# Engine orders from ten rehearsals ranked by latest start, the retention's decay moved into its keys, and the context sum moved into PSUM

### What does this kernel compute?

```python
x = x + 0.5 * L0_ffn(layernorm(x))     # FP4 block quantization, gate/up/down of width 704     (f0)
x = x + L0_attn(layernorm(x))          # retention in blocks of 128 rows                       (a0)
x = x + 0.5 * L0_ffn(layernorm(x))     #                                                       (f0)
x = x + 0.5 * L1_ffn(layernorm(x))     # soft mixture: 8 experts x 128 slots, MLP of width 1024 (f1)
x = x + L1_attn(layernorm(x))          # causal softmax attention, 16 heads of 16, LoRA         (a1)
x = x + 0.5 * L1_ffn(layernorm(x))     #                                                       (f1)

# L0_attn, with decays[i, j] = 0.99 ** (i - j) for j <= i within a block of 128 rows
v = x @ Wv * (1.0 - DECAY)
k, q = sigmoid(x @ Wk + bk), sigmoid(x @ Wq + bq)
a = einsum('bntd,bnsd->bnts', q, k) * decays
y = einsum('bnts,bnsv->bntv', a, v)
kv_blk = einsum('bntd,bntv->bndv', k, v * decays[T_BLK - 1, :, None])
kv = einsum('nm,bmdv->bndv', block_decays, shifted(kv_blk))
y = y + einsum('bntd,bndv->bntv', q, kv) * decays[:, :1]
return y @ Wo

# L1_ffn
logits = einsum('bsd,etd->bset', rms_norm(x), rms_norm(slot_embeds))
slots = einsum('bsd,bset->betd', xn, softmax(logits, axis=experts))
out = einsum('bnd,bsn->bsd', gelu(slots @ w1) @ w2, softmax(logits, axis=all slots))
```

### Which lines change?

It alters five things.

1. The rehearsal is played ten times. After each, `latest` walks the graph of what was done backwards and finds for each piece how much time lay behind its start; the next rehearsal breaks ties by that instead of by nominal time, and the order with the shortest rehearsed end is kept. A rehearsal that gets stuck ends the series.
2. The prices change: VectorE and GpSimd operations that touch only SBUF exclude one another in the rehearsal (`port`), and fixed costs, rates and signal delays are new.
3. In the retention the decay factor sits in the keys' scale (`C_KB`) instead of in a second, decayed copy of the values. `vf`, its GpSimd operations and half of `v` go; VectorE makes the low half of `v` from PSUM, and the cast of the score tile moves from ScalarE to VectorE.
4. In the attention the sum of the two context parts is written to PSUM (`cs`, in bank 3) instead of SBUF, and the bank is given free later.
5. The mixture layer's normalized rows get a buffer of their own (`xn`) instead of sharing `u` with the exponentials, and the waits change to match.

```diff
--- before.py
+++ after.py
@@ -20,7 +20,7 @@
 BETA = DECAY ** P
-C_ID, C_MASK, C_VB, C_OUT, C_BF = 0, 128, 256, 257, 258
+C_ID, C_MASK, C_KB, C_OUT, C_BF = 0, 128, 256, 257, 258
 C_ALL = C_BF + 288
@@ -123,7 +123,7 @@
     c[:, C_MASK:C_MASK + P] = np.where(i[:, None] <= i[None, :], AS / (QS * QS) * DECAY ** (-i[:, None]), 0.0)
-    c[:, C_VB] = DECAY * DECAY ** (P - 1 - i)
+    c[:, C_KB] = QS * DECAY * DECAY ** (P - 1 - i)
     c[:, C_OUT] = DECAY ** i / (YS * WS)
@@ -183,21 +183,23 @@
 
-    def note(self, cost, table=None, columns=0.0):
-        self.notes.append(["op", cost, table, None, 0, columns])
+    def note(self, cost, table=None, columns=0.0, port=False):
+        self.notes.append(["op", cost, table, None, 0, columns, port])
         return self
...
 
-    def each(self, out, rate):
+    def each(self, out, rate=1.0):
         n = 1
...
 
-    def vec(self, out, rate=1.05):
-        return self.note(150 + self.each(out, 1.85) if self.kind == "pool" else 75 + 1.15 * self.each(out, rate))
+    def vec(self, out, rate=1.04, port=False):
+        if self.kind == "pool":
+            return self.note(290 + self.each(out, 1.65), port=True)
+        return self.note(130 + self.each(out, rate), port=port)
 
@@ -208,26 +210,30 @@
     def activation(self, out, src, func, scale=1.0, bias=0.0, accum_out=None):
-        plain = func in (mybir.ActivationFunctionType.Copy, mybir.ActivationFunctionType.Relu)
-        return self.note((150 if accum_out is None else 330) + self.each(out, 0.853), None if plain else func)
+        plain = func in (mybir.ActivationFunctionType.Copy, mybir.ActivationFunctionType.Identity, mybir.ActivationFunctionType.Abs)
+        rows = sum(not isinstance(z, (int, float)) for z in (scale, bias))
+        return self.note((155 if accum_out is None else 345) + 100 * rows + self.each(out, 0.87), None if plain else func)
+
+    def far(self, *aps):
+        return any(z.name == "psum" for z in aps)
 
     def tensor_copy(self, out, src):
-        return self.vec(out, 0.75)
+        return self.vec(out, 0.53 if not self.far(out, src) else 1.04, not self.far(out, src))
 
     def tensor_tensor(self, out, l, r, op):
-        return self.note(630) if op == mybir.AluOpType.pow else self.vec(out)
-
-    def tensor_scalar(self, out, *args):
-        return self.note(150 + self.each(out, 3.75)) if self.kind == "pool" else self.vec(out, 0.55)
-
-    def scalar_tensor_tensor(self, out, *args):
-        return self.vec(out)
+        return self.note(900, port=True) if op == mybir.AluOpType.pow else self.vec(out, port=not self.far(out, l, r))
+
+    def tensor_scalar(self, out, src, *args):
+        return self.note(150 + self.each(out, 3.75)) if self.kind == "pool" else self.vec(out, 0.55, not self.far(out, src))
+
+    def scalar_tensor_tensor(self, out, l, c, r, *args):
+        return self.vec(out, port=not self.far(out, l, r))
 
...
     def reciprocal(self, out, *args):
-        return self.vec(out, 6.2)
+        return self.vec(out, 6.4)
 
@@ -242,14 +248,15 @@
 
-LAG = {"pe": 200.0, "act": 160.0, "dve": 120.0, "pool": 110.0, "sp": 2200.0}
+LAG = {"pe": 200.0, "act": 130.0, "dve": 110.0, "pool": 100.0, "sp": 2200.0}
+ROUNDS = 10
 
...
     def __init__(self, at, gen, notes):
-        self.at, self.gen, self.notes = at, gen, notes
+        self.at, self.gen, self.notes, self.n = at, gen, notes, 0
         self.then = next(gen, None)
@@ -261,9 +268,55 @@
         self.piece = list(self.notes)
+        self.n += 1
 
...
 def rehearse(programs, sems):
+
+    late, best = None, None
+    for _ in range(ROUNDS):
+        order, end, late = rehearsal(programs, sems, late)
+        if late is None:
+            break
+        if best is None or end < best[1]:
+            best = order, end
+    return best
+
+
+def latest(done, end):
+
+    users, last = {}, {}
+    for i, (key, work, needs) in enumerate(done):
+        if key[:2] in last:
+            users.setdefault(last[key[:2]], []).append((i, 0.0))
+        last[key[:2]] = i
+        for j, offset in needs:
+            if j != i:
+                users.setdefault(j, []).append((i, offset))
+    sources, left, room = {}, [len(users.get(i, ())) for i in range(len(done))], [0.0] * len(done)
+    for j, those in users.items():
+        for i, offset in those:
+            sources.setdefault(i, []).append((j, offset))
+    clock = {key[0]: 0.0 for key, _, _ in done}
+    ready = {en: [] for en in clock}
+    for i, n in enumerate(left):
+        if not n:
+            ready[done[i][0][0]].append(i)
+    out = {}
+    while len(out) < len(done):
+        t, _, en, i = min((max(clock[en], room[i]), -i, en, i) for en in ready for i in ready[en])
+        ready[en].remove(i)
+        clock[en] = t + done[i][1]
+        out[done[i][0]] = end - clock[en]
+        for j, offset in sources.get(i, ()):
+            room[j] = max(room[j], clock[en] - offset)
+            left[j] -= 1
+            if not left[j]:
+                ready[done[j][0][0]].append(j)
+    return out
+
+
+def rehearsal(programs, sems, late):
 
@@ -272,7 +325,12 @@
         order[en], clock[en] = [], 0.0
-    came = {k: [] for k in sems}
+    came, maker, done = {k: [] for k in sems}, {k: [] for k in sems}, []
+    port = {"dve": 0.0, "pool": 0.0}
+
+    def due(en, part):
+        return part.due if late is None else late.get((en, part.at, part.n), part.due)
+
     active = {}
@@ -323,17 +381,25 @@
                 t = start(en, part)
-                if t is not None and (best is None or (t, part.due) < best[0]):
-                    best = ((t, part.due), en, part)
+                if t is not None and (best is None or (t, due(en, part)) < best[0]):
+                    best = ((t, due(en, part)), en, part)
         if best is None:
...
         (t, _), en, part = best
+        began, needs, me, work = t, [], len(done), 0.0
         signals = []
...
             if n[0] == "wait":
-                t = t + 60 if n[1] == "dve" else max(t, came[n[1]][n[2] - 1])
+                if n[1] == "dve":
+                    t += 30
+                else:
+                    t = max(t, came[n[1]][n[2] - 1])
+                    needs.append((maker[n[1]][n[2] - 1], work - 130.0))
             elif n[0] == "take":
                 held.add(n[1])
+                if n[1] in freed:
+                    name, value = freed[n[1]]
+                    needs.append((maker[name][value - 1], -200.0))
             elif n[0] == "after":
@@ -343,10 +409,17 @@
                     active[int(t // 3413.3)] = active.get(int(t // 3413.3), 0) + n[5]
+                if n[6]:
+                    t = max(t, port["pool" if en == "dve" else "dve"])
                 t += 2 * n[1] if slow else n[1]
+                work += n[1]
+                if n[6]:
+                    port[en] = t
                 if n[3]:
                     came[n[3]] += [t + LAG[en]] * n[4]
+                    maker[n[3]] += [me] * n[4]
                     signals.append(n[3])
+        done.append(((en, part.at, part.n), work, needs))
         clock[en] = t
@@ -357,8 +430,11 @@
     left = sorted((p.due, en, p.gen.__name__, p.piece[:3]) for en in programs for p in parts[en] if p.due is not None)
-    assert not left, (left[:25], held, [v for v in freed.items()])
-    return order, max(clock.values())
+    assert not left or late is not None, (left[:25], held, [v for v in freed.items()])
+    if left:
+        return order, 0.0, None
+    end = max(clock.values())
+    return order, end, latest(done, end)
 
...
@@ -462,7 +538,7 @@
               "kf": sb("a0kf", [P, 2, T], f32, stB), "kT": sb("a0kT", [P, 2, 2, T], f16, stB), "qf": sb("a0qf", [P, 2, T], f32, stB),
-              "kn": sb("a0kn", [P, 2, 2, D], f16, stB), "vf": sb("a0vf", [P, 2, 2, D], f32, stB), "v": sb("a0v", [P, 2, 2, 2, D], f16, stB),
+              "kn": sb("a0kn", [P, 2, 2, D], f16, stB), "vf": sb("a0vf", [P, 2, 2, D], f32, stB), "v": sb("a0v", [P, 2, 2, D], f16, stB),
               "af": sb("a0af", [P, 2, P], f32, stB), "a": sb("a0a", [P, 2, 2, P], f16, stB), "S": sb("a0S", [P, 2, D], f32, stB),
@@ -475,6 +551,7 @@
         u = sb("f1u", [P, 2, 512], f32, stD)
+        xn = sb("f1xn", [P, NT, D], f32, stD)
         dd = sb("f1d", [P, NS], f32, stD)
...
@@ -807,14 +884,14 @@
                     q.wait_ge("a0_al", i + 1)
-                    vv, am = a0["v"][:, n % 2, :, :, :], a0["a"][:, n % 2, :, :]
+                    vv, am = a0["v"][:, n % 2, :, :], a0["a"][:, n % 2, :, :]
                     if n > 0:
...
                         cs = slice(c * P, (c + 1) * P)
-                        ins = three(v[:, cs], vv[:, 0, 0, cs], vv[:, 1, 0, cs], am[:, 0, :], am[:, 1, :], True, n == 0)
+                        ins = three(v[:, cs], vv[:, 0, cs], vv[:, 1, cs], am[:, 0, :], am[:, 1, :], True, n == 0)
                         if n > 0:
@@ -827,7 +904,7 @@
                             cs = slice(c * P, (c + 1) * P)
```

(76 more changed lines are left out.)

### What did one profiled run look like?

How to read it: one execution, slowest core, us unless ns; L and a number is a source line. 1 busy time by engine, 2 the same in 40 slices (tenths; PEclk the granted TensorE clock), 3 DMA queues, 4 the chain that set the end, 5 groups by cost and what they waited for, 6 DMA issues and landing times.

```text
span 2813.3 us, 55762 instructions
## 1 busy us (share of the span) xinstructions
PE 2402.9 (85%) x23228; PEld 1836.1 (65%) x23228; DVE 1990.1 (71%) x3433; ACT 1643.1 (58%) x2772; POOL 948.4 (34%) x695
## 2 busy tenths in 40 slices
PE   1788787877999999879888989898989788898888
PEld 1456565654787676657675766676757567777777
DVE  7689998888687886777677677768686864444441
ACT  2245565555656776566656575656666566566654
POOL 0133333331232332153534444353526262222212
PEclk9799999998999999999999989998989999999999
DMA  3100000000000000000000000000000000000000
GB/s 128 47 1 1 1 1 1 1 1 1 1 1 1 1 1 3 22 13 13 13 13 13 13 2 24 2 24 2 24 9 18 16 2 9 8 1 9 9 9 9
DMA packets 34842, 32.89 MB, mean 12 GB/s; under 512 B 7648, under 2 KB 33952, under 8 KB 34592
## 3 DMA queue, kind: packets, MB, share of 16 engines
q1 hardware_dynamic: 34592, 29.33, 3.2%
HBM read 12.28 MB, written 4.19 MB: 6 GB/s over the span
## 4 chain that ended last, share of the span: by engine, by line
PE 56%; DVE 25%; ACT 8%; issue 5%; POOL 4%; SPq 1%; DMA 1%; DVEq 0%; POOLq 0%; ACTq 0%
PE psum L625 14%; PE psum L626 13%; PE psum L627 13%; PE psum L631 4%; PE psum L1057 2%; DVE a1pr L1792 2%; PE psum L1059 2%; PE psum L1058 2%; PE psum L908 1%; POOL f1hT L2051 1%; DVE a1nm L1769 1%; PE psum L961 1%; DVE a1c L1810 1%; DVE f1e L1903 1%; PE psum L938 1%
## 5 line engine op out<-in xcount | busy, mean ns | idle before, releaser
L2051 POOL TENSOR_TENSOR f1hT<-f1g,f1hT 128x512 f16<-128x512 f32 x256 | 310.6, 1220 | 710.2 <-ACT f1hT L1445 710.1
L2038 POOL TENSOR_TENSOR a1pr<-a1PT,a1pr 128x1024 f16<-128x1024 f32 (+1 forms) x176 | 350.1, 1991 | 327.5 <-DVE a1pr L1792 327.5
L625 PE MATMUL psum<-f1sl,f1w1h 128*128 128x256 f16 x1024 | 286.8, 280 | 27.9 <-ACT f1g L1440 22.4
L625 PE MATMUL psum<-f1w2h,f1hT 128*128 128x256 f16 x1024 | 281.5, 275 | 11.9 <-POOL f1hT L2051 11.3
L626 PE MATMUL psum<-f1sl,f1w1h 128*128 128x256 f16 x1024 | 286.1, 279 | 0.0
L627 PE MATMUL psum<-f1sl,f1w1l 128*128 128x256 f16 x1024 | 285.8, 279 | 0.0
L626 PE MATMUL psum<-f1w2l,f1hT 128*128 128x256 f16 x1024 | 280.7, 274 | 0.0
L627 PE MATMUL psum<-f1w2h,f1hT 128*128 128x256 f16 x1024 | 280.6, 274 | 0.0
L1769 DVE TENSOR_REDUCE a1nm<-psum 128x2 f32<-128x768 f32 (+3 forms) x176 | 197.9, 1124 | 58.9 <-PE psum L888 58.5
L1792 DVE CAST a1pr<-a1PT 128x1024 f16<-128x1024 f32 (+1 forms) x176 | 155.1, 886 | 79.4 <-ACT a1PT L1341 51.9
L2015 POOL TENSOR_TENSOR f0h<-f0Y,f0sc 128x704 f32<-128x704 f32 x64 | 92.5, 1445 | 319.5 <-DVE f0Y L1637 319.5
(11 more groups left out here) (335 smaller groups left out, 7235.7 us busy)
## 6 DMA issues: line engine op xcount, KB each, us to landing
a1Q<-a1st SPq DMA_DIRECT2D x96, 64.0 KB, 2.6
a1K<-a1st SPq DMA_DIRECT2D x96, 64.0 KB, 2.6
x<-in_L_attn_x SPq DMA_DIRECT2D x8, 512.0 KB, 8.7
out<-x SPq DMA_DIRECT2D x8, 512.0 KB, 2.9
wslot<-in_L_ffn_w SPq DMA_DIRECT2D x1, 1024.0 KB, 7.8
wraw<-in_L_ffn_w SPq DMA_DIRECT2D x1, 1024.0 KB, 5.5
wslot<-in_L_ffn_slot_embeds SPq DMA_DIRECT2D x1, 1024.0 KB, 7.8
a1Q<-a1mr SPq DMA_DIRECT2D x64, 4.0 KB, 1.7
```

Source lines behind the costliest of these rows:

```text
L625: e.matmul(out, lh, rh, start=start, stop=False)
L2038: e.tensor_tensor(a1["pr"][:, i % 2, 1, :, 0:w], a1["PT"][:, i % 2, :, 0:w], a1["pr"][:, i % 2, 0, :, 0:w], ALU.subtract).then_inc(s["a1_pl"])
L2051: e.tensor_tensor(hT1[:, 1, 2 * hp:2 * hp + 2, :], gg[:, hp % 2, :, :], hT1[:, 0, 2 * hp:2 * hp + 2, :], ALU.subtract).then_inc(s["f1_hl"])
```

### How fast was the old version?

| | |
|---|---|
| median of three runs | 2816.69 us (2813.75 to 2818.23) |
| profiled execution, time | 2815.24 us |
| profiled execution, span | 2813.3 us, mean granted clock 0.946 |
| PE busy | 2402.9 us (85%) |
| VectorE (DVE) busy | 1990.1 us (71%) |
| ScalarE (ACT) busy | 1643.1 us (58%) |
| GpSimd (POOL) busy | 948.4 us (34%) |
| chain that ended last | PE 56%, DVE 25%, ACT 8%, issue 5%, POOL 4% |

### What did the forecast say?

The prediction took TensorE, waiting in pieces, as the bound from about 100 to 2700 us, with VectorE as full from 200 to 600. Terms of -7, -8, -7 and -30 summed to -52 us, 2765 us, 8 in 10 between 2705 and 2815.

### What happened to the run time?

Faster: a run takes 3.0% less time than it did.

The changed kernel takes 2729.34 us (2726.93 to 2740.86) against 2817.24 us; the ratio is 0.9698, with a 95% interval of 0.9669 to 0.9727. That is 88 us or 3.0% less.

The account below looks back on a forecast made before the run.

Parts of the forecast that it names:

- TensorE's idle time is the room for a gain: Whole kernel: matmuls stay as they are, so a gain can only come from TensorE's 319 us idle between 100 and 2700 us.
- The order, ranked and at the new prices: Whole kernel: ranking by latest start brings pieces TensorE waits for ahead of work with slack; a tenth of idle, -30 us.
- The data flow: Retention, context product and expert layer's buffer: three terms of -7, -8 and -7 us, 22 us of savings.
- The retention's part: Retention: four-step relay becomes ScalarE plus one VectorE subtraction; GpSimd's 74 us vanish, VectorE gains 13 and near 10; -7 us.
- The context's product: Attention: product falls from median 0.70 towards 0.29 us, 26 us of VectorE; TensorE saw 19 us of waits; -8 us.
- The buffer of the mixture layer's normalized rows: Expert layer: own buffer lets it begin before the last exponentials; TensorE waited 16 us for it; -7 us.
- The way to the other side: Whole kernel: order best only in rehearsal adds waits (+40), retention's VectorE work +10, giving 2845 us; slower 0.12.

### Why was the prediction right, and which terms were mis-sized?

**The main cause.** Two thirds of the 88 us come from playing the rehearsal ten times, ranked by latest start, and keeping the order with the shortest rehearsed end. With one rehearsal and everything else of the change in place the kernel took 2785.96 us instead of 2729.34, so 57 us hang on it (60 when each time is set against the kernel before on its own chip). At the old prices, with four rehearsals, it was worth about as much, 2800.05 to 2752.43 us, 48 us. TensorE's busy time hardly differs between one rehearsal and ten (2385.6 and 2379.6 us); its idle time does (404.8 and 359.5 us). The choice is essential: the ranked order with the longest rehearsed end of the ten took 2802.53 us, 17 us more than the unranked one. Ranking makes orders that differ, some much better and some worse, and the rehearsed end, the time at which the build's own price list says an order would finish, tells them apart. Whether ten orders made to differ in some other way would have served as well was not tried: what is shown is what repetition, ranking and choice are worth together.

What follows rests on TensorE's busy and idle time in one profiled execution of each kernel:

| kernel | span | busy | idle | granted clock |
|---|---|---|---|---|
| before | 2813.3 | 2402.9 | 410.4 | 0.946 |
| new data flow; old prices, one rehearsal | 2797.4 | 2404.4 | 393.0 | 0.944 |
| old data flow; new prices, ten rehearsals | 2772.0 | 2398.4 | 373.6 | 0.944 |
| new data flow and prices, one rehearsal | 2790.4 | 2385.6 | 404.8 | 0.954 |
| all of the change, longest rehearsed end | 2808.8 | 2405.7 | 403.1 | 0.946 |
| all of the change, second rehearsal's order | 2742.8 | 2374.3 | 368.5 | 0.958 |
| changed kernel | 2739.1 | 2379.6 | 359.5 | 0.955 |

**That TensorE's idle time is the room for a gain** held for 51 of the 74 us between the profiled spans, and 51 us is close to the 52 that the forecast took out of idle time. Between 100 and 2700 us TensorE was idle for 319 of 2,600 us; after the change it is busy there for 2320.9, so idle for 279. The step that a gain can come out of idle time only was wrong: the other 23 us are shorter busy time of the same matmuls. The forecast did not count that a fuller TensorE also ran at a higher clock in places. From 775 to 800 us both kernels kept it busy without a gap and had the full clock, 2.4 GHz. From 750 to 775 us the kernel before kept it busy for 22.05 of 25 us at a granted clock of 0.85, and the changed one for all 25 at 1.00:

```profile
725.00:750.00 25.00, 21.89 (x172) 17.50 (x171) 18.66 (x36) 16.02 (x28) 3.42 (x2) 0.94 0.01 2
750.00:775.00 25.00, 22.05 (x143) 15.73 (x142) 12.88 (x20) 17.68 (x28) 5.96 (x5) 0.85 0.00 1
775.00:800.00 25.00, 25.00 (x202) 19.72 (x200) 22.37 (x42) 18.36 (x28) 11.08 (x9) 1.00 0.00 1
```

```profile
725.00:750.00 25.00, 25.00 (x203) 19.78 (x201) 20.32 (x34) 21.24 (x35) 8.42 (x7) 1.00 0.01 1
750.00:775.00 25.00, 25.00 (x189) 18.50 (x188) 21.09 (x38) 18.94 (x30) 8.76 (x7) 1.00 0.01 1
775.00:800.00 25.00, 25.00 (x212) 20.59 (x210) 23.00 (x41) 15.97 (x27) 12.26 (x10) 1.00 0.00 1
```

(The first three lines are windows of the kernel before, the other three of the changed kernel.) The Trainium skill says in "TensorE: Matmul & The Clock Gate", section "What's actually happening", that a gate sets the array's clock to 1.2 or 2.4 GHz by how busy the engine has lately been; these rows agree with it. It is not so everywhere: from 2200 to 2600 us the changed kernel kept TensorE busy for 362.43 us at 0.94, and the same kernel with one rehearsal for 354.99 us at 0.97. Over the whole span the clock rose from 0.946 to 0.955. That is not an effect of the rehearsals alone: with one rehearsal it was 0.954 as well.

**The order, ranked and at the new prices, put at a tenth of the idle time, -30 us, was mis-sized.** It measured -41 us on the old data flow and -71 us on the new one (2800.05 to 2729.34 us), of which the rehearsals are 57 and the new prices with one rehearsal 14 (2800.05 to 2785.96). In idle time alone it was nearer: 410.4 to 373.6 us on the old data flow, 393.0 to 359.5 on the new. The waits named as its targets, those for the feed-forward layer's hidden tile (f0hT), attention's maxima (a1nm) and the mixture layer's GELU output (f1g), were 82.6 us before, 68.2 (44.0 + 12.8 + 11.4) with all of the change but one rehearsal, and 44.9 with ten. The waits for attention's exponentials (a1PT) and for the transposed queries' copy (a1Q) were 19.3, 43.1 (27.4 + 15.7) and 54.2 us; most of their growth came without the ranked rehearsals. The 45 us of idle time between one rehearsal and ten lie at the start (9.3 us before 200 us), at the end (10.2 us after 2600), and from 600 to 1000 (11.7) and 2200 to 2600 us (7.4). From 200 to 600 us, where VectorE is busy for 92% of the time, they are 0.8 us.

**The data flow, put at -7 - 8 - 7 = -22 us, was too much alone and too little in company.** With the old prices and the old single rehearsal it gave 12 us (2800.05 against 2811.6). Beside the new scheduler, that is the new prices and the ten rehearsals, it gave 42 (2729.34 against 2770.88). A sum of separate terms has no place for that: the two parts give 12 and 41 us alone, and 88 together. Of the 42 us, 19 go with the better order that the search found: the order of the second rehearsal, whose rehearsed end of 2711.8 us is near the 2717.6 of the new scheduler on the old data flow, took 2748.56 us and the chosen one 2729.34. The other 22 us (27 when each is set against the kernel before on its own chip) separate two orders of almost equal rehearsed end, and most of them are busy time: TensorE is busy for 2374.3 against 2398.4 us and idle for 368.5 against 373.6.

The same split holds for the whole. Idle time adds up nearly as a sum should: the data flow alone takes 17.4 us off (22 were forecast), the scheduler alone 36.8 (30 were forecast), and both 50.9. Busy time does not: +1.5 and -4.5 us alone, -23.3 together. The granted clock goes with it in all the executions: 0.944 to 0.948 with either part alone, 0.955 to 0.958 with both. What raises it is open. It is up with the new data flow and prices and one rehearsal (0.953 to 0.961), and not up with the whole change and the order of the longest rehearsed end (0.944 to 0.950). Which of the three data changes matters was not tried. That the data flow helps because its durations are steadier (the context's product alone had a median of 0.93 us and up to 2.13 without it) is argued only, and the idle times do not show it.

**The retention's part**, put at -7 us, was right in its mechanism. GpSimd's relay is gone, and where 23 us more of VectorE's work were feared, its busy time between 200 and 600 us grew by 5.7. TensorE's waits for the retention's values, keys and scores, of which the kernel before had these two among others,

```profile
PE psum L625 <- DVE a0a L1698: 8.6, 5, 2.3
PE psum L625 <- POOL a0v L2028: 4.9, 4, 2.2
```

were 19.1 us in all before, 10.9 with the data flow alone, 17.6 with the scheduler alone and 7.8 in the changed kernel. The wait for GpSimd's a0v is gone. That TensorE is busy for 9.8 us more from 200 to 600 us does not show the term: with the scheduler alone, and the old relay, it was 10.4 us more.

**The context's product**, put at -8 us, went from 0.70 us to 0.29 us as forecast, and the wait of TensorE for it from 19.0 to 7.8 us. Not all of that is the product's own: with the scheduler alone, and the product still slow, the wait was 10.1 us. Before, both of its inputs lay in SBUF; now one lies in PSUM, and its longest is 293 ns. "SBUF — State Buffer" of the Trainium skill, section "SBUF: two separate sides", has VectorE operations with two SBUF inputs and GpSimd operations that read SBUF take turns at one pair of ports, each for a whole instruction. The trace agrees with it: GpSimd's operations beside it last 1.2 and 2.0 us in the mean, delays of up to 1.8 us vanished with the SBUF input, and the sum just ahead of the product, which read one input from PSUM before the change too, never took longer than 293 ns:

```profile
L1808 DVE TENSOR_TENSOR a1c<-psum,a1c x64: 276/284/293, 1199.7 to 2332.2; 128x128 f32<-128x128 f32 x64
```

So it is not only semaphores that hold an engine up here.

**The buffer of the mixture layer's normalized rows**, put at -7 us, removed its wait (16.1 us before, 0.3 after), but the wait for the exponentials in the buffer that they shared rose from 2.0 to 11.9 us. So 6 of the 18 us went, and the rest was moved, not saved. No kernel had this buffer alone.

**The way to the other side**, an order that fits only the rehearsal and comes out slower, did not happen; that the ranked order with the longest rehearsed end took 2802.53 us shows how near it lay. The rehearsal at the new prices put the four measured orders of the same kernel in the right sequence, each 30 to 41 us short of the chip.

### What carries over to other kernels?

When the order of pieces is fixed at build time, make many orders and let a price list choose: here the two orders with the shortest and the longest rehearsed end of ten lay 73 us apart on the chip and 62.5 in the rehearsal, more than all the data-flow changes gave alone. Compare rehearsed ends only within one price list and one data flow, and measure two or three of the orders, because an order is flattered by the list it was searched with. Changes of the data flow (an operand moved to PSUM, a shorter relay) should be timed together with the search, not before it: here they gave 12 us alone and 42 beside it. And read the busy and the idle time of the fullest engine apart: here the forecast's idle time came out, 51 us against 52, and the miss was 23 us of busy time at another granted clock.

### What had not been expected

A price list does not have to be right in its level to rank orders. On the new data flow the old list fell short of the chip by 90 to 101 us and the new one by 30 to 41, and both put their own orders, two and four, in the right sequence. Across the lists they fail. Played at the new prices, the ranked order found at the old ones ends at 2787.5 us; that is 35 us later than the unranked order of the new list (2752.6), while on the chip it is 34 us faster (2752.4 against 2786.0).

The cast of the score tile took over the delay that the subtraction behind it had had. The subtraction reads two SBUF tiles and had a median of 449 ns and a longest of 1360; now, right behind the cast, it takes 291 to 294 ns, and the cast, 227 ns in the median, takes up to 918.
